# The attention front of an eight-core mixer and MLP: sums by trees on two engines, overlap added by TensorE

## The chip, the cores and the metric

The kernel runs on the eight NeuronCores of one Trainium2 chip. Each core works on its own two tiles of 128 rows, and no core waits for another. The metric is device microseconds of the slowest core, the median of several executions. A profiled execution gives one trace per core.

## What is computed

The reference has two parts. With x and a context c of shape (8, 256, 512), seen as 32 heads of 8 rows:

```python
# part 1, for each batch entry b and head h, i and j over the head's 8 rows, l along 512
kv  = c[i, l] * c[j, l]
y   = causal_convolution(kv, ssm_kernel[h])[l] + kv * D[h]
out = sum over i of y[i, j, l] * layernorm(x)[i, l]
x   = x + tanh(g_xattn) * out
# part 2, six blocks on layernorm(x)
h = gelu(x @ W1[i].T + B1[i])
x = h @ W2[i].T + B2[i] + x          # then a layernorm with gain and offset, but for the last block
# result: x + tanh(g_ffn) * (what the six blocks gave)
```

kv is symmetric in i and j, so only pairs with a distance up to 4 (cyclic within the head) are convolved.

## The kernel before, in words

The front (part 1) works on tiles A and B of a core. A tile holds two heads (h = 0, 1) of all eight batch entries, 8 rows each. PE turns the context and the normalised x (`turn_context`, `turn_q`), so that positions lie on the partitions (four blocks `lt` of 128). POOL and DVE form the pairs (`far_pairs`, `near_pairs`, with squares by ACT), and PE convolves them with a Toeplitz matrix of taps (`conv`, L483): block `lt` takes `lt + 1` matmuls of 288 columns. The skip weight D is added to the first block of taps by `add_skip` (L862), and the convolution of a head waits for it.

The work is cut into eight units: unit = 4 T + 2 h + piece, where piece 0 holds the blocks (0, 3) and piece 1 the blocks (1, 2). For each unit DVE multiplies the convolution in PSUM by q (`products`, L871), which leaves eight terms of 176 elements in one of three `prod` buffers. Then the eight terms are added (`add_up`). POOL does it by halving, 704, 352 and 176 elements; DVE by one `tensor_reduce`. `SUMMED_BY` (L116) says who does which unit. The terms of 11 positions overlap the 8 rows of a head: DVE's `fold` (L902) adds the three positions that run over, and ACT (tile A) or DVE (tile B) copies the other five. The result `mixT` is turned back by PE (`turn_out`, L514), and `add_mix` adds it to x. `norm(0, X)` normalises the result, PE turns it (`turn(0, X)`, L523), and part 2 begins.

In part 2 a product with W1 is an `up`, one with W2 a `down`. The order on PE is written out by `steps(L)` (L69). In block 0 it is: five ups of tile A, down(0) of A, turn_out(B), up, down(1), up, down(2) to down(4), turn(0, B), down(5), down(6), the ups of B, and then both tiles together. Weights are split in two parts each: ACT rounds the high part, and `split_lo` (L366) on POOL or DVE subtracts it from the weight. `hidden_lo` (L376) does the same for the hidden values. down(0) waits for the split of piece 0 of W2 and for the first `hidden_lo`. The pieces 0 to 3 of W2 (`EARLY_SPLITS`) are split during the front.

Each engine runs its instructions in the order in which they are written, and the engines wait for each other by semaphores. `link` makes an instruction wait for the one before it on the same engine. `keep_warm(n)` (L585) issues n matmuls of the identity that nobody reads; each, like every full float32 matmul, makes two records in the trace, a transpose only one. Loads are issued by SP in the order written, but for the skip vector, which POOL issues.

## Time and profile before

| | |
|---|---|
| median of 3 runs | 341.61 us (341.43 to 341.72) |
| the profiled execution | 341.98 us, span of its slowest core 339.0 us |
| PE busy | 317.0 us, 94% of the span |
| DVE busy | 237.4 us, 70% |
| ACT busy | 193.0 us, 57% |
| POOL busy | 104.8 us, 31% |

The profile is of one execution, on the slowest of the cores (core 4). Times are in microseconds from the start of its span. PE is TensorE's matmuls, DVE VectorE, ACT ScalarE, POOL GpSimd, SP the engine that issues loads. Busy time of PE is that of records, which overlap a little. The granted clock is a share of 2.4 GHz: 0.50 is 1.2 GHz. In a line of an engine's order of time, the bracket gives how long the engine stood idle before it and what released it.

### The profile page before, as it was taken

The numbers are of one execution on the slowest core, as the hardware profiler recorded it, in microseconds if no ns is written. First come the engines' busy times: TensorE is split into PE (matmuls) and PEld (weight loads), VectorE is DVE, ScalarE is ACT, GpSimd is POOL, SyncE is SP. The second block draws the span as 40 slices with busy tenths as digits, with TensorE's granted clock in tenths as the row PEclk, the third lists the DMA queues.
The fourth block names the chain that finished last, engine by engine and source line by source line (L and its number), as shares of the span: only waits on it lengthen the run. The fifth ranks groups of instructions, "written<-read, shape, count | busy, mean of one in ns | idle before, by whom it ended". The sixth has DMA issues, their size and how long they took to land.

```text
span 339.0 us, 5455 instructions; the slowest of 8 cores (336.1 to 339.0 us)
## 1 busy us (share of the span) xinstructions
PE 317.0 (94%) x1984; PEld 278.6 (82%) x1984; DVE 237.4 (70%) x389; ACT 193.0 (57%) x380; POOL 104.8 (31%) x119
## 2 busy tenths in 40 slices
PE   5596867999999999999999999999999999998995
PEld 5374667989888899889999889998898998897984
DVE  3669997786467969369974579773599754799411
ACT  3056041687527959059884179781499750797420
POOL 3478473400019300048000084000390000794000
PEclk9599895999999999999999999999999999999999
DMA  7991003477951599703799205998137894065001
GB/s 146 308 261 70 1 0 124 132 228 263 262 204 29 208 276 309 260 7 126 249 296 338 80 10 207 257 326 241 49 126 245 270 313 135 0 219 155 2 0 62
DMA packets 11289, 57.56 MB, mean 170 GB/s; under 512 B 1792, under 2 KB 1792, under 8 KB 5120
## 3 DMA queue, kind: packets, MB, share of 16 engines
q1 hardware_dynamic: 11232, 57.22, 53.3%
q8 instruction: 16, 0.26, 0.3%
q0 software_dynamic: 32, 0.00, 0.3%
q14 instruction: 9, 0.07, 0.1%
HBM read 56.70 MB, written 0.52 MB: 169 GB/s over the span
## 4 chain that ended last, share of the span: by engine, by line
PE 81%; DVE 9%; DMA 4%; issue 2%; POOL 1%; ACT 1%; POOLq 0%; DVEq 0%
PE ps L581 13%; PE ps L583 12%; PE ps L582 12%; PE ps L554 10%; PE ps L566 10%; PE ps L567 9%; PE ps L568 9%; PE ps L508 3%; DMA skip_sb<-skip 3%; DVE summed L898 2%; DMA w_raw<-w 2%; PE ps L532 1%; DVE w_lo L370 1%; DVE prod L883 1%; DVE prod L886 1%
## 5 line engine op out<-in xcount | busy, mean ns | idle before, releaser
L566 PE MATMUL ps<-xT_hi,w_hi 128*128 128x256 f32 x296 | 82.6, 279 | 1.5 <-DVE w_lo L370 1.1
L567 PE MATMUL ps<-xT_lo,w_hi 128*128 128x256 f32 x296 | 82.0, 277 | 0.0
L568 PE MATMUL ps<-xT_hi,w_lo 128*128 128x256 f32 x296 | 82.0, 277 | 0.0
L689 ACT ACTIVATE h_hi<-ps,b 128x256 fp32r<-128x256 f32 (+1 forms) x118 | 51.8, 439 | 51.0 <-PE ps L568 28.4
L566 PEld LDWEIGHTS ps<-xT_hi,w_hi 128*128 128x128 f32 x296 | 55.6, 188 | 6.9 <-issue 3.9
L777 POOL TENSOR_SCALAR var_eps<-mv 128x1 f32<-128x1 f32 x12 | 3.5, 291 | 185.1 <-DVE mv L931 185.1
L370 DVE TENSOR_TENSOR w_lo<-w_raw,w_hi 128x1024 fp32r<-128x1024 f32 x40 | 55.2, 1381 | 6.7 <-ACT w_hi L674 6.0
L567 PEld LDWEIGHTS ps<-xT_lo,w_hi 128*128 128x128 f32 x296 | 55.7, 188 | 2.6
L568 PEld LDWEIGHTS ps<-xT_hi,w_lo 128*128 128x128 f32 x296 | 55.6, 188 | 0.0
L385 DVE TENSOR_TENSOR h_lo<-ps,h_hi 128x256 fp32r<-128x256 f32 (+1 forms) x101 | 37.9, 379 | 22.9 <-ACT ps L690 22.8
L554 PEld LDWEIGHTS ps<-xT_full,w_raw 128*128 128x128 f32 x352 | 43.3, 197 | 3.6 <-issue 1.7
L554 PE MATMUL ps<-xT_full,w_raw 128*128 128x128 f32 x352 | 44.4, 283 | 0.4 <-DVE prod L890 0.4
L674 ACT ACTIVATE w_hi<-w_raw 128x1024 fp32r<-128x1024 f32 x40 | 42.8, 1071 | 2.4 <-DMA w_raw<-w 2.4
L690 ACT ACTIVATE ps<-ps,b 128x256 f32<-128x256 f32 (+1 forms) x101 | 42.8, 423 | 0.0
L581 PE MATMUL ps<-w_hi_a,h_hi 128*128 128x512 f32 x96 | 40.5, 422 | 0.9 <-DVE h_lo L385 0.9
L581 PE MATMUL ps<-w_hi_b,h_hi 128*128 128x512 f32 x96 | 38.2, 398 | 0.0
L582 PE MATMUL ps<-w_lo_a,h_hi 128*128 128x512 f32 x96 | 38.2, 398 | 0.0
L583 PE MATMUL ps<-w_hi_a,h_lo 128*128 128x512 f32 x96 | 38.0, 396 | 0.0
L583 PE MATMUL ps<-w_hi_b,h_lo 128*128 128x512 f32 x96 | 37.8, 393 | 0.0
L582 PE MATMUL ps<-w_lo_b,h_hi 128*128 128x512 f32 x96 | 37.5, 391 | 0.0
L370 DVE TENSOR_TENSOR w_lo_b<-w_raw,w_hi_b 128x1024 fp32r<-128x1024 f32 x24 | 30.4, 1266 | 9.0 <-ACT w_hi_b L674 8.4
L370 DVE TENSOR_TENSOR w_lo_a<-w_raw,w_hi_a 128x1024 fp32r<-128x1024 f32 x22 | 31.4, 1429 | 4.1 <-ACT w_hi_a L674 3.7
(91 smaller groups left out, 463.7 us busy)
## 6 DMA issues: line engine op xcount, KB each, us to landing
w_raw<-w SPq DMA_DIRECT2D x48, 1024.0 KB, 7.7
vec_b<-bias SPq DMA_DIRECT2D x6, 256.0 KB, 11.6
vec_gamma<-gamma SPq DMA_DIRECT2D x5, 256.0 KB, 9.0
vec_beta<-beta SPq DMA_DIRECT2D x5, 256.0 KB, 9.6
lags<-taps SPq DMA_DIRECT2D x4, 256.0 KB, 8.4
ca<-ctx_in SPq DMA_DIRECT2D x2, 256.0 KB, 6.1
y<-x SPq DMA_DIRECT2D x2, 256.0 KB, 8.3
mixed_out<-base SPq DMA_DIRECT2D x2, 256.0 KB, 2.1
```

The lines of the kernel that those rows point to most:

```text
L370: eng.tensor_tensor(flat(lo), flat(raw), flat(hi).bitcast(F32), ALU.subtract).then_inc(w_lo_ready[split_engine(item)], 1)
L385: eng.tensor_tensor(h_lo[:, t, c], full, h_hi[:, t, c].bitcast(F32), ALU.subtract).then_inc(h_ready[lo_engine(L, t, who)], 1)
L554: last = pe.matmul(ps[:, bank, 0:P], w1_raw[:, (t // 4) % 2, t % 4, c * P:(c + 1) * P], xT_full[:, c, cols(who)], start=(c == 0), stop=(c ...
L566: pe.matmul(acc_h, hi, xT_hi[:, c, :], start=(c == 0), stop=False)
L567: pe.matmul(acc_h, hi, xT_lo[:, c, :], start=False, stop=False)
L568: last = pe.matmul(acc_h, lo, xT_hi[:, c, :], start=False, stop=(c == LC - 1))
L581: pe.matmul(acc, h_hi[:, t, rows], hi, start=(t == 0), stop=False)
L582: pe.matmul(acc, h_hi[:, t, rows], lo, start=False, stop=False)
L583: pe.matmul(acc, h_lo[:, t, rows], hi, start=False, stop=(t == NH - 1)).then_inc(down_done, 1)
L674: act.activation(flat(hi), flat(raw), ACT.Copy).then_inc(w_hi_ready, 1)
L689: act.activation(h_hi[:, t, c], source, ACT.Gelu, bias=bias)
L690: act.activation(into, source, ACT.Gelu, bias=bias).then_inc(gelu_done, 1)
```

## The change

- The engines that add up alternate: POOL takes units 0, 2, 4, 6 and DVE 1, 3, 5, 7.
- DVE adds by halving as POOL does, with a scratch that is also the later `vec_gamma` and `vec_beta`. The last step on either engine (`last_sums`) writes straight into `mixT`: the eight positions of the head into one half, the three that run over into another. `fold`, `mix_copied` and ACT's copies go.
- `turn_out` adds the two halves: for each of four blocks two matmuls by the identity, accumulated, in place of one transpose.
- Convolution results have four places in PSUM (`Y_BANKS`) and not two.
- Only the gaps of `prod` are cleared, not whole buffers.
- x of each tile is loaded ahead of the taps; the skip vector is loaded by ACT.
- The first normalisation: POOL takes the power, DVE the rest. `add_skip` of the heads 1 to 3 stands between the products. `first_stats(A)`, pairs and `first_rstd` come first on DVE.
- More `keep_warm`: 9 and 14 in place of 5 and 3. `turn_q(A)` stands ahead of the last matmul of the convolution of unit 0. `turn(0, A)` comes after the last convolution.
- The split of piece 0 of W2 stands on POOL behind `add_up(6)`, and that of piece 1 is DVE's, behind `add_up(7)`.
- In `norm`, small instructions with two tensors become `tensor_scalar`.

```diff
-    SUMMED_BY = ("pool", "pool", "dve", "dve", "pool", "dve", "pool", "dve")
+    SUMMED_BY = ("pool", "dve", "pool", "dve", "pool", "dve", "pool", "dve")
+    Y_BANKS = (0, 2, 6, 0, 4, 2, 0, 4)
...
-        if item in EARLY_SPLITS:
-            return "dve" if item[2] >= 2 else "pool"
+        if item == EARLY_SPLITS[0]:
+            return "pool"
...
+        vec_both = sb("vec_both", [P, 2, D])
+        vec_gamma, vec_beta = vec_both[:, 0, :], vec_both[:, 1, :]
+        halves_dve = free_view(vec_both, 0, [[1, BUF // 2]])
...
+            mixT = sb("mixT", [P, 2, NT, LC, P], F32, scope)
...
+        def y_before(unit):
+
+            return next((m for m in range(unit - 1, -1, -1) if Y_BANKS[m] == Y_BANKS[unit]), None)
...
+        def last_sums(eng, unit, both):
 
             T, h, (lt0, lt1) = unit // 4, unit // 2 % 2, PIECES[unit % 2]
-            return free_view(mixT, (T * LC + lt0) * P + h * NB * R + first,
-                             [[(lt1 - lt0) * P, 2], [R, NB], [1, count]])
+            into = (T * LC + lt0) * P + h * NB * R
+            for over, first, count in ((0, 0, R), (1, R, SPAN - R)):
+                last = eng.tensor_tensor(free_view(mixT, over * NT * LC * P + into,
+                                                   [[(lt1 - lt0) * P, 2], [R, NB], [1, count]]),
+                                         free_view(both, first, [[NB * SPAN, 2], [SPAN, NB], [1, count]]),
+                                         free_view(both, ROW + first, [[NB * SPAN, 2], [SPAN, NB], [1, count]]), ALU.add)
+            return last
+
+        def clear_gaps(eng, slot):
+
+            at = slot * BUF
+            eng.memset(free_view(prod, at + R, [[SPAN, TERMS * 2 * NB], [1, SPAN - R]]), 0.0).then_inc(prod_zero, 1)
+            eng.memset(free_view(prod, at + (ND + 1) * ROW, [[SPAN, (ND - 1) * 2 * NB], [1, SPAN - R]]), 0.0
+                       ).then_inc(prod_zero, 1)
...
+            sp.dma_start(ca[:, A, :], ctx_in[A]).then_inc(dma_c[A], 16)
+            sp.dma_start(y1[:, A, :], x[A]).then_inc(dma_x[A], 16)
+            load_lags(0)
+            sp.dma_start(ca[:, B, :], ctx_in[B]).then_inc(dma_c[B], 16)
+            sp.dma_start(y1[:, B, :], x[B]).then_inc(dma_x[B], 16)
+            load_lags(1)
...
-                if s == 0 and unit == 4 * NT - 2:
+                if s == 0 and y_before(unit) is not None:
+                    pe.wait_ge(y_used, y_before(unit) + 1)
+                elif s == 0 and Y_BANKS[unit] == C_BANK:
                     pe.wait_ge(cT_ready, NT)
                     pe.wait_ge(qT_ready, NT)
-                elif s == 0 and unit >= 2:
-                    pe.wait_ge(y_used, 4 * NT - 3 if unit == 4 * NT - 1 else unit - 1)
...
             def turn_out(T):
-                pe.wait_ge(mix_ready, 4 * (T + 1))
-                pe.wait_ge(mix_copied, 4 * (T + 1))
+                pe.wait_ge(gap_zero, 1)
+                for eng in ("pool", "dve"):
+                    pe.wait_ge(terms_summed[eng], SUMMED_BY[:4 * (T + 1)].count(eng))
                 if T:
                     pe.wait_ge(xT_act, HALF * norm_no(0, A))
                 for c in range(LC):
-                    last = pe.transpose(ps_o[:, c * P:(c + 1) * P], mixT[:, T, c, :], ident[:])
+                    for over in (0, 1):
+                        last = pe.matmul(ps_o[:, c * P:(c + 1) * P], mixT[:, over, T, c, :], ident[:],
+                                         start=(over == 0), stop=(over == 1))
                 last.then_inc(out_turned, 1)
...
             keep_warm(5)
+            keep_warm(4)
             turn_context(A)
-            keep_warm(3)
+            keep_warm(14)
             conv(A, 0, 0)
-            conv(A, 0, 3)
-            turn_q(A)
+            conv(A, 0, 3, before_last=lambda: turn_q(A))
             turn_context(B)
...
-            conv(B, 1, 2, before_last=lambda: turn(0, A))
+            conv(B, 1, 2)
+            turn(0, A)
...
+            act.dma_start(skip_sb[:], bass.AP(tensor=skip.tensor, offset=0, ap=[[0, P], [1, HEADS]])
+                          ).then_inc(dma_skip, 16)
...
-            for unit in range(4):
-                act.wait_ge(terms_summed[SUMMED_BY[unit]], sum_no(unit))
-                over = SPAN - R
-                act.activation(mix_rows(unit, over, R - over), sum_rows(unit, over, R - over), ACT.Copy
-                               ).then_inc(mix_copied, 1)
...
+            def first_power(T):
+                link(pool.tensor_scalar(ln1[:, T, 0:1], mv1[:, T, 1:2], EPS, None, ALU.add))
+                pool.tensor_tensor(ln1[:, T, 2:3], ln1[:, T, 0:1], half_power[:], ALU.pow).then_inc(power1, 1)
...
-            pool.memset(prod[:, 1], 0.0).then_inc(prod_zero, 1)
-            first_rstd(A)
-            first_rstd(B)
+            clear_gaps(pool, 1)
+            pool.memset(free_view(mixT, NT * LC * P + SPAN - R, [[R, NT * LC * 2 * NB], [1, 2 * R - SPAN]]), 0.0
+                        ).then_inc(gap_zero, 1)
+            first_power(A)
+            first_power(B)
             pool_pairs(B, 0)
             add_up(0)
-            add_up(1)
             pool_pairs(B, 1)
-            split_lo(pool, EARLY_SPLITS[0])
+            add_up(2)
             variance_power(0, A)
             add_up(4)
             add_up(6)
+            split_lo(pool, EARLY_SPLITS[0])
             hidden_lo(pool, 0, 0, A)
             hidden_lo(pool, 0, 1, A)
-            split_lo(pool, EARLY_SPLITS[1])
             for L in range(NL):
...
+            def first_rstd(T):
+
+                dve.wait_ge(power1, T + 1)
+                ve, tmp, power, nmr = [ln1[:, T, i:i + 1] for i in range(4)]
+                link(dve.tensor_scalar(tmp, power, ve, power, ALU.mult, ALU.mult))
+                link(dve.tensor_scalar(tmp, tmp, -0.5, 1.5, ALU.mult, ALU.add))
+                link(dve.tensor_scalar(power, power, tmp, None, ALU.mult))
+                dve.tensor_scalar(nmr, mv1[:, T, 0:1], power, -1.0, ALU.mult, ALU.mult).then_inc(rstd1, 1)
...
-                dve.tensor_reduce(free_view(summed, unit * ROW, [[1, ROW]]),
-                                  free_view(prod, (unit % PROD_SLOTS) * BUF, [[1, ROW], [ROW, TERMS]]), AX_X, ALU.add
-                                  ).then_inc(terms_summed["dve"], 1)
-
-            def fold(unit):
-
-                dve.wait_ge(terms_summed[SUMMED_BY[unit]], sum_no(unit))
-                over = SPAN - R
-                dve.tensor_tensor(mix_rows(unit, 0, over), sum_rows(unit, 0, over), sum_rows(unit, R, over), ALU.add
-                                  ).then_inc(mix_ready, 1)
-                if unit // 4 == B:
-                    dve.tensor_copy(mix_rows(unit, over, R - over), sum_rows(unit, over, R - over)
-                                    ).then_inc(mix_copied, 1)
+                at, half = (unit % PROD_SLOTS) * BUF, BUF // 2
+                link(dve.tensor_tensor(halves_dve[:], free_view(prod, at, [[1, half]]),
+                                       free_view(prod, at + half, [[1, half]]), ALU.add))
+                link(dve.tensor_tensor(halves_dve[:, 0:half // 2], halves_dve[:, 0:half // 2],
+                                       halves_dve[:, half // 2:], ALU.add))
+                last_sums(dve, unit, vec_both).then_inc(terms_summed["dve"], 1)
...
-                link(dve.scalar_tensor_tensor(out=tmp, in0=var, scalar=EPS, in1=power, op0=ALU.add, op1=ALU.mult))
-                link(dve.tensor_scalar(tmp2, tmp, power, -0.5, ALU.mult, ALU.mult))
-                link(dve.scalar_tensor_tensor(out=rstd, in0=tmp2, scalar=1.5, in1=power, op0=ALU.add, op1=ALU.mult))
+                link(dve.tensor_scalar(tmp, power, var_eps[:], power, ALU.mult, ALU.mult))
+                link(dve.tensor_scalar(tmp2, tmp, -0.5, 1.5, ALU.mult, ALU.add))
+                link(dve.tensor_scalar(rstd, tmp2, power, None, ALU.mult))
...
-            dve.memset(prod[:, 0], 0.0).then_inc(prod_zero, 1)
-            dve.memset(prod[:, 2], 0.0).then_inc(prod_zero, 1)
+            clear_gaps(dve, 0)
+            clear_gaps(dve, 2)
             first_stats(A)
-            add_skip(0)
             dve.wait_ge(cT_ready, 1)
             far_pairs(dve, A, 0)
-            for lt in range(LC):
+            near_pairs(dve, A, 0, 0, 0).then_inc(pairs_first, 1)
+            first_rstd(A)
+            add_skip(0)
+            for lt in range(1, LC):
                 near_pairs(dve, A, 0, lt, 0).then_inc(pairs_first, 1)
             first_stats(B)
-            add_skip(1)
-            add_skip(2)
-            add_skip(3)
             for lt in range(LC):
                 near_pairs(dve, A, 1, lt, 1)
             far_pairs(dve, A, 1).then_inc(pairs_first, 1)
-            dve.wait_ge(prod_zero, PROD_SLOTS)
+            first_rstd(B)
+            dve.wait_ge(prod_zero, 2 * PROD_SLOTS)
             dve.wait_ge(qT_ready, 1)
             products(0)
+            add_skip(1)
             products(1)
+            add_up(1)
             products(2)
-            add_up(2)
+            add_skip(2)
             products(3)
             add_up(3)
-            fold(0)
-            fold(1)
-            fold(2)
-            fold(3)
+            add_skip(3)
             dve.wait_ge(qT_ready, 2)
             products(4)
             add_mix(A)
             norm(0, A, lambda: products(5))
+            add_up(5)
             products(6)
-            add_up(5)
             products(7)
-            fold(4)
-            fold(5)
             add_up(7)
-            fold(6)
-            fold(7)
+            split_lo(dve, EARLY_SPLITS[1])
             add_mix(B)
             norm(0, B, lambda: split_lo(dve, EARLY_SPLITS[2]))
```

## Rows read from the trace of the kernel before

**Rows 1.** Cores and their spans: the fastest core.

```profile
core 7: 336.1 us, clock 0.984
```

**Rows 2.** Stretches: us, busy of PE, PEld, DVE, ACT, POOL, clock, DMA share, GB/s.

```profile
12.40:15.50 3.10, 3.06 (x7) 2.23 (x8) 3.06 (x11) 0.00 (x0) 1.09 (x3) 0.50 1.03 360
...
31.40:52.80 21.40, 13.52 (x72) 10.74 (x72) 21.13 (x45) 4.39 (x13) 12.46 (x13) 0.87 0.09 23
...
52.80:57.00 4.20, 4.19 (x17) 3.91 (x18) 2.74 (x4) 0.63 (x2) 1.19 (x2) 0.50 0.32 137
...
103.00:158.00 55.00, 54.91 (x368) 49.04 (x368) 40.48 (x61) 36.33 (x73) 19.38 (x17) 1.00 0.55 178
```

**Rows 3.** Landings by tile: x (y1), context (ca), then the skip vector.

```profile
DMA to landing us min/median/max: 6.4/8.3/10.1
...
DMA to landing us min/median/max: 2.6/6.1/9.6
...
DMA to landing us min/median/max: 9.4/9.4/9.4
```

**Rows 4.** SP in order of time: start, us, instruction.

```profile
2.58 0.43 SPq L429 DMA_DIRECT2D ca<-ctx_in  x1
3.06 0.83 SPq L432 DMA_DIRECT2D y<-x  x1
```

**Rows 5.** DVE in order of time, start of the front: start, us, instruction, idle before.

```profile
11.41 0.35 DVE L868 SCALAR_TENSOR_TENSOR lags<-anti,skip_sb,lags 128x128 f32<-128x128 f32 x1 [2.42 <-DMA skip_sb<-skip]
...
14.80 1.16 DVE L351 TENSOR_TENSOR pairs<-cT 128x192 f32<-128x192 f32 x4
...
18.66 0.43 DVE L883 TENSOR_TENSOR prod<-ps,qT 128x256 f32<-128x256 f32 x1 [2.49 <-ACT qT L632]
```

**Rows 6.** DVE in order of time, sums and norm of tile A.

```profile
31.26 2.34 DVE L906 TENSOR_TENSOR mixT<-summed 128x48 f32<-128x48 f32 x4
...
38.03 1.26 DVE L937 SCALAR_TENSOR_TENSOR ln<-mv,ln 128x1 f32<-128x1 f32 x1
39.33 0.21 DVE L938 TENSOR_SCALAR ln<-ln 128x1 f32<-128x1 f32 x1
...
41.12 0.41 DVE L883 TENSOR_TENSOR prod<-ps,qT 128x256 f32<-128x256 f32 x1
...
42.57 2.59 DVE L898 TENSOR_REDUCE summed<-prod 128x176 f32<-128x1408 f32 x1
...
46.90 2.40 DVE L909 COPY mixT<-summed 128x80 f32<-128x80 f32 x1
```

**Rows 7.** POOL in order of time.

```profile
15.19 1.18 POOL L763 TENSOR_SCALAR ln<-ln 128x1 f32<-128x1 f32 x1
...
23.48 0.94 POOL L788 TENSOR_TENSOR halves<-halves 128x352 f32<-128x352 f32 x1
...
30.83 2.35 POOL L370 TENSOR_TENSOR w_lo_a<-w_raw,w_hi_a 128x1024 fp32r<-128x1024 f32 x1
...
42.73 1.69 POOL L786 TENSOR_TENSOR halves<-prod 128x704 f32<-128x704 f32 x1 [1.82 <-DVE prod L890]
...
49.19 0.46 POOL L385 TENSOR_TENSOR h_lo<-h_full,h_hi 128x128 fp32r<-128x128 f32 x1
```

**Rows 8.** PE in order of time.

```profile
1.69 2.50 PE L588 MATMUL ps<-ident 128*128 128x128 f32 x10 [1.69 <-POOL ident L817]
...
12.45 4.78 PE L508 MATMUL ps<-pairs,lags 128*128 128x288 f32 x10 [6.12 <-DVE pairs L351]
...
17.93 5.08 PE L508 MATMUL ps<-pairs,lags 128*128 128x288 f32 x20
...
52.81 1.08 PE L520 MATMUL ps<-ident,mixT 128*128 128x128 f32 x4 [4.41 <-DVE mixT L906]
...
60.13 0.60 PE L532 MATMUL ps<-ident,xn 128*128 128x128 f32 x4
```

**Rows 9.** The chain that ended last: one step of down(1).

```profile
55.60 0.43 PE ps L581
```

More of the change, by code:

```diff
@@ L258, in mixer_mlp_kernel @@
         ps = ctx.enter_context(nc.psum_tensor("ps", [P, 8, 512], F32))
-        Y_BANK, C_BANK, Q_BANK, O_BANK, S_BANK = 0, 4, 5, 6, 7
+        C_BANK, Q_BANK, O_BANK, S_BANK = 4, 5, 6, 7
         ps_o, ps_s = ps[:, O_BANK, :], ps[:, S_BANK, :]
-        T_BANK, T_BANK_DVE, ACC_BANKS = O_BANK, C_BANK, (S_BANK, Y_BANK)
-        def y_bank(unit):
-            return {4 * NT - 2: C_BANK, 4 * NT - 1: Y_BANK}.get(unit, Y_BANK + 2 * (unit % 2))
+        T_BANK, T_BANK_DVE, ACC_BANKS = O_BANK, C_BANK, (S_BANK, 0)
+        def y_before(unit):
+            return next((m for m in range(unit - 1, -1, -1) if Y_BANKS[m] == Y_BANKS[unit]), None)
         def bank_view(bank, offset, dims):
@@ L426, in load_lags @@
                                                     ap=[[1, P], [1, D]])).then_inc(dma_lags[h], 16)
-            for T in range(NT):
-                sp.dma_start(ca[:, T, :], ctx_in[T]).then_inc(dma_c[T], 16)
-                if T == 0:
-                    load_lags(0)
-                sp.dma_start(y1[:, T, :], x[T]).then_inc(dma_x[T], 16)
-                if T == 0:
-                    load_lags(1)
+            sp.dma_start(ca[:, A, :], ctx_in[A]).then_inc(dma_c[A], 16)
[4 more added lines that the diff above has]
+            load_lags(1)
             load_lags(2)
@@ L507, in conv @@
                         pe.wait_ge(pairs_first, mt + 1)
-                    last = pe.matmul(ps[:, y_bank(unit) + s, 0:PAIRS],
+                    last = pe.matmul(ps[:, Y_BANKS[unit] + s, 0:PAIRS],
                                      lags[:, 2 * T + h, (lt - mt) * P:(lt - mt + 1) * P], pairs[:, 2 * T + h, mt, :],
@@ L754, in _ @@
             link = linker(pool, pool_chain)
-            def first_rstd(T):
+            def first_power(T):
                 pool.wait_ge(stats1, T + 1)
-                mean, var = mv1[:, T, 0:1], mv1[:, T, 1:2]
-                ve, tmp, rstd, nmr = [ln1[:, T, i:i + 1] for i in range(4)]
-                link(pool.tensor_scalar(ve, var, EPS, None, ALU.add))
-                link(pool.tensor_tensor(rstd, ve, half_power[:], ALU.pow))
-                link(pool.tensor_scalar(tmp, ve, rstd, rstd, ALU.mult, ALU.mult))
-                link(pool.tensor_scalar(tmp, tmp, -0.5, 1.5, ALU.mult, ALU.add))
-                link(pool.tensor_tensor(rstd, rstd, tmp, ALU.mult))
-                pool.tensor_scalar(nmr, mean, rstd, -1.0, ALU.mult, ALU.mult).then_inc(rstd1, 1)
+                link(pool.tensor_scalar(ln1[:, T, 0:1], mv1[:, T, 1:2], EPS, None, ALU.add))
+                pool.tensor_tensor(ln1[:, T, 2:3], ln1[:, T, 0:1], half_power[:], ALU.pow).then_inc(power1, 1)
             def pool_pairs(T, h):
@@ L788, in add_up @@
                 link(pool.tensor_tensor(halves[:, 0:half // 2], halves[:, 0:half // 2], halves[:, half // 2:], ALU.add))
-                pool.tensor_tensor(free_view(summed, unit * ROW, [[1, ROW]]), halves[:, 0:ROW],
-                                   halves[:, ROW:2 * ROW], ALU.add).then_inc(terms_summed["pool"], 1)
+                last_sums(pool, unit, halves).then_inc(terms_summed["pool"], 1)
             def residual(L, X):
@@ L881, in products @@
                     p_at = (unit % PROD_SLOTS) * BUF + s * NB * SPAN
-                    bank = y_bank(unit)
+                    bank = Y_BANKS[unit]
                     dve.tensor_tensor(free_view(prod, p_at, [[ROW, ND], [SPAN, NB], [1, R]]),
```

15 lines of the change are left out of this document (3 added, 12 removed).

## The prediction, made before the changed kernel was built

> **What bounds the kernel now.** I read the cores first [rows 1], then a table of stretches [rows 2], then the landings and each engine in order of time up to 62 us [rows 3 to 9]. In a middle layer (103 to 158 us) PE is busy 54.91 of 55.00 us at clock 1.00 [rows 2], and nothing in the diff touches that work: only the front can move. From 31.4 to 52.8 us DVE is busy 21.13 of 21.40 us and PE 13.52: DVE bounds the front, with products, sums and folds, and PE stands 4.41 us before it can turn the mix of tile B at 52.81 [rows 8]. From there PE is the bound again, at clock 0.50 at first. So I take the start of turn(0, B), 60.13 [rows 8], as the mark: behind it the order of work is unchanged, 278.9 us of the span follow, and the weight loads there are issued on PE's progress and move along. A gain at the mark is a gain at the end. The profiled execution took 341.98 us (span 339.0), the median of the runs shown is 341.61: I sum against 341.98 and take off 0.37.
>
> **Start, up to the first products.** x of tile A now goes ahead of the first taps. Two loads issued one after the other, ca and x of tile B, landed at 2.58 + 9.6 = 12.2 and 3.06 + 10.1 = 13.2 [rows 3, 4]: a place is worth 1 us, so x of A lands near 7 instead of 8. PE runs 18 warm-up records before it turns the context instead of 10, which took 2.50 us [rows 8]: the context is ready some 1.8 us later, just when the statistics of A are done, and hides behind them. The reciprocal root on POOL and the four small instructions now on DVE (0.24 us each, from the pitch of L938 [rows 6]) give add_skip(0) at 10.4 to 10.7.
> The skip vector held add_skip(0) back until 11.41 [rows 5]. It is now issued by ACT behind its table load, near 2.2. By its own row, 9.4 us over POOL's queue [rows 3], it would land at 11.6; by the fastest load shown, 2.6 us (the low end of ca), at 4.8. I take it to be in time, nearer the second, since the loads that it competes with are those of before and POOL's software queue isn't used; if not, +0.6 us.
> The Trainium skill (DMA: Bandwidth & Descriptors, section Queues, rings and completion order) says that each DMA engine serves its queues in turn, packet by packet. By that a tiny load on a queue of its own lands early; the row of POOL's queue shows 9.4 us for just such a load, so the trace doesn't bear it out.
> PE idled 6.12 us before the first convolution and ran ten records in 4.78 us at clock 0.50, where twenty took 5.08 later [rows 2, 8]. Now 28 more records fill the wait up to 9.7, so I take full clock: 2.4 us instead of 4.8, and q of tile A ready near 14. But DVE isn't there. x of B lands one place earlier, 12.2; then statistics (0.9), the pairs of head 1 (1.16 + 0.2 [rows 5]), POOL's power held back by them to 15.3, four small instructions: first products at 16.3 instead of 18.66 [rows 5]. 2.4 us won.
>
> **The sums.** Products of a unit keep 1.45 us (41.12 to the reduction at 42.57 [rows 6]). A tree on DVE replaces a reduction of 2.59. The trace has no tree there. From the slope between 1024 and 128 elements of DVE additions (1.2 and 0.29 us) its steps of 704, 352, 128 and 48 elements take 0.89, 0.52, 0.29 and 0.19, with links 1.8 us alone; the lower end is this, the upper end this plus one POOL instruction at each handover (+3). POOL's tree is 1.69 + 0.94 + 0.46 [rows 7] and 0.25 for the overlap, with gaps 3.45, about as before. DVE's folds and copies go: 2.34 us for the first four, 2.40 for one copy [rows 6], 1.2 for the rest.
> The price is a port. L906's four folds took 2.34 us behind POOL's split (30.83 to 33.18), L937 on one element 1.26 beside POOL's addition, the copy L909 2.40 until POOL's split at 46.87 was over, POOL's L763 on one element 1.18 behind DVE's pairs. The reduction at 42.57 ran beside POOL's L786 at 42.73 and neither was longer than elsewhere [rows 6, 7]. So the change puts instructions that exclude POOL's in place of one that doesn't, and each link of a tree hands the port over. I take a block at every handover, since four of the five rows do.
> The Trainium skill (SBUF — State Buffer, section Who interferes with whom) has this as a rule: a vector instruction with two SBUF inputs and a GpSimd one that reads SBUF exclude each other for a whole instruction, a tensor_reduce never does. It speaks against the change; the trace agrees with it, by the 2.34 and the 2.59 us above.
> By that: products(1), add_skip(1) to 19.4, tree(1) to 23.0; products(2), add_skip(2), products(3) to 26.35, tree(3) to 30.2 (3.6 and 3.9 us instead of 1.8). PE idles some 1.7 us before units 2 and 4, which wait for add_skip, at no cost: the trees are later anyway. turn_out(A) is 8 full matmuls, 16 records of 0.11 instead of 4: 30.2 to 31.95. add_mix, statistics, products(5), norm: xn(A) at 36.6, where it was 41.2. tree(5) beside add_up(4) to 40.0, products(6) to 41.35, add_up(6) beside tree(7) to 46.1. The sums stand at 46.4, before at 52.6. With no block at all add_up(6) ends near 40.2.
>
> **What is late next.** The change also moves POOL's split_lo of w2 piece 0 from 30.83 [rows 7] to behind add_up(6), and the first two hidden_lo follow it. PE's order is five ups, down(0), then turn_out(B), and down(0) needs both. So it starts at 46.1 + 2.36 + 0.46 = 48.9, where it ran at 47.5 before; turn_out(B) is queued behind it, and add_mix(B) on DVE behind that. PE has idled since 43.5, 5.4 us. After idles of 6.12 and 4.41 us its clock was 0.50, and 4.2 us after the restart at 52.81 still [rows 2, 8]. At that level down(0) takes 3 x 0.43 [rows 9] = 1.3, and the 16 records 0.22 each (0.88 us for four, 52.81 to the next group at 53.69) = 3.5, with the drain 3.7, instead of 1.1. Tile B's mix is turned at 48.9 + 1.3 + 3.7 = 53.9. Before it was 53.9: the 6.2 us of the sums are given back whole.
> What is left: xn(B) was ready at 59.0; three one-element instructions in tensor_scalar form save 0.15, so 58.9. PE needed 6.4 us from 53.69 to 60.13, most of them at half clock; with the restart 3.9 us earlier the clock rises near 54 and it needs 4.5, so it waits for xn. turn(0, B) starts at 58.9 instead of 60.13: 1.2 won, 341.98 - 1.2 = 340.8, on the median's scale 340.4.
> At nothing I cost: ACT's four copies (nobody is queued behind them but later work of ACT), the shorter memsets (DVE waits for x after them), SP's load of the third quarter of w2 (it waits for the splits of pieces 0 and 1, as before near 49 us, and is used after the mark), and the norms of later layers, which PE covers (0.09 us idle in 55; uncovered 0.15 us each).
>
> **Rivals.** (a) The handovers cost half or nothing: the trees meet less, or POOL doesn't get in between linked instructions. For it: L938 ran its 0.21 us beside POOL [rows 6]; against it the stretched rows. Half: down(0) at 46, turn(0, B) at 56, 337.5 us. Nothing: down(0) at 43.0, PE hardly idle before it, down and turn 2.4 us at full clock, xn 5.0 later: 50.5 to 53, so 332 to 334.5. (b) Slower, by one mechanism: the moved split is the gate and comes later still. DVE's own split of piece 1 (1.2 us, two SBUF inputs) is ready within 0.3 us of POOL's; if it gets the port first, and POOL has lost 0.6 to a late skip vector, down(0) is at 50.7. It decides from 50.1 on, where turn(0, B) is no earlier than 60.13. At 50.7 it is 60.7, and a late x of B on the slowest core (cores differ by 2.9 us [rows 1]) adds up to 1: 341.9 to 343, I say 342.6. Against it: POOL's split stands right behind its own add. (c) The change shortens the sums, but nothing passes the gate, down(0) at 50.1: 341.6.
>
> **Chances.** Forecast 0.42 (own range 338.9 to 341.9), (a) 0.28, (b) 0.20, (c) 0.10. A measurement tells about 0.2% (0.7 us) from no change. The forecast's case gives 0.34 faster, 0.06 same, 0.02 slower; with the others faster 0.62, same 0.16, slower 0.22. Range 335.0 to 342.8: it leaves out the best of (a) and a little of (b).
>
> **What would show it.** Start: first convolution at clock 1.00, products near 16.3. Blocks: tree steps of 704 elements well over 0.89 us; all at 0.9 would prove (a). Gate: PE's longest wait ahead of L581, released by POOL, not ahead of turn_out. Clock: 16 records of 0.21 us there. I am wrong if a sum releases turn_out(B), or if POOL's split starts before 44 us.

## The result, and the profile after

The changed kernel took 344.41 us (median of 4 runs, 343.87 to 344.88) against 341.67 for the kernel before in the same comparison: ratio 1.0077, 95% interval 1.0054 to 1.0099. It is slower by 0.8%, where 340.4 was forecast and the range ended at 342.8. The profiled execution took 344.71 us, its slowest core (core 0) 342.9 us from first to last instruction; before it was 341.98 and 339.0. In some executions one die ran at a lower clock and took some 5% longer: the medians below may include such executions, while the ratios and the single executions named leave them out.

The page of the changed kernel: the span, and the group of PE with the longest waits (at the end of the line: idle before it, by whom most of it ended).

```profile
span 342.9 us, 5567 instructions; the slowest of 8 cores (338.2 to 342.9 us)
...
L592 PE MATMUL ps<-w_hi_a,h_hi 128*128 128x512 f32 x96 | 40.5, 422 | 10.2 <-POOL h_lo L394 6.6
```

The page names one culprit, POOL's `h_lo` in the front (6.6 of 10.2 us), and with it one would stop at the front. That gate was in the forecast. The other 3.7 us, which are waits for DVE, were not. Stretches of the same core (columns as in [rows 2]):

```profile
10.00:14.00 4.00, 3.46 (x20) 2.70 (x19) 3.90 (x14) 1.45 (x3) 1.02 (x2) 1.00 1.00 239
24.20:27.40 3.20, 3.20 (x7) 2.29 (x8) 3.13 (x8) 1.73 (x2) 3.12 (x3) 0.51 0.85 306
49.60:54.60 5.00, 4.97 (x20) 4.71 (x21) 0.00 (x0) 0.00 (x0) 0.71 (x2) 0.50 0.61 210
...
103.00:158.00 55.00, 53.52 (x349) 46.92 (x349) 41.59 (x60) 35.77 (x71) 17.23 (x17) 1.00 0.54 170
```

The last line answers to that of [rows 2]: PE was busy 54.91 of 55.00 us there and now is for 53.52, at the same full clock, in layers that were to stay as they were. From 31.4 to 52.8 us DVE is busy for 16.11 us instead of 21.13, as the change intended.

Where the time sits is read from the record of one transpose, `turn(L, X)`. From 55 us on the first of its records is `turn(0, B)`, the mark of the prediction, the last belongs to `turn(5, B)`: "60.3 to 296.1" holds the five layers between. First the kernel after on core 0, then the kernel before on core 4, each from the view of one line's instructions:

```profile
L543 PE MATMUL ps<-ident,xn x44: 270/273/329, 60.3 to 296.1; 128*128 128x128 f32 x44
```

```profile
L532 PE MATMUL ps<-ident,xn x44: 271/272/277, 60.1 to 292.0; 128*128 128x128 f32 x44
```

The mark stands where it stood (60.26 against 60.13 [rows 8]; over the eight cores its mean moved from 59.1 to 58.6, so 0.6 us earlier, 1.2 were forecast). The five layers take 235.8 us instead of 231.9: **3.9 us, more than the whole loss**. The rest behind them is 46.8 instead of 47.0, so 3.7 us are lost behind the mark. The two rows are of different cores, but the other cores agree: over all eight, the five layers take 235.7 us on average instead of 231.6.

**What is behind the 3.9.** PE's waits behind 100 us, kernel after (in all, times, longest):

```profile
PE ps L592 <- DVE h_lo L394: 3.7, 5, 0.7
```

Five waits of 0.73 us, one a layer, always ahead of the first `down(A)` behind `turn(L, B)`. The last of them stands behind `turn(5, B)`, outside the five layers:

```profile
300.73 0.47 PE L592 MATMUL ps<-w_hi_a,h_hi 128*128 128x512 f32 x1 [0.73 <-DVE h_lo L394]
```

Before, the trace has a single one, of 0.93 us at 306.42, in the last layer too. So the sum of the five, 3.7 us, is equal to the loss only by chance. The 3.9 us of the five layers are four waits (from `turn(L, B)` to `turn(L + 1, A)` the four stretches together take 2.8 us more) and the longer norms: from `turn(L, A)` to `turn(L, B)` it is 6.25 us instead of 6.05, five times, 1.0 us. The first stretch, up to `turn(1, A)`, takes 0.1 us more. Behind `turn(5, B)`, 0.73 us in place of 0.93 gives back 0.2.

Now the two vector engines ahead of one such wait, in order of time, kernel after on core 0 (L943 makes xn, L955 `xT_lo` of A and of B; POOL's L806 is the multiply in `residual`):

```profile
102.49 0.27 DVE L940 TENSOR_SCALAR ln<-ln,var_eps 128x1 f32<-128x1 f32 x1 [0.80 <-POOL ln L781]
...
103.24 0.76 DVE L943 TENSOR_SCALAR xn<-base,mv,ln 128x512 f32<-128x512 f32 x1
103.26 0.46 POOL L394 TENSOR_TENSOR h_lo<-h_full,h_hi 128x128 fp32r<-128x128 f32 x1 [0.29 <-ACT h_full L702]
...
105.22 1.27 POOL L806 TENSOR_TENSOR base<-xn,vec_both 128x512 f32<-128x512 f32 x1
105.39 3.32 DVE L955 TENSOR_TENSOR xT_lo<-xT_full,xT_hi 128x512 fp32r<-128x512 f32 x2
...
108.64 0.28 DVE L394 TENSOR_TENSOR h_lo<-ps,h_hi 128x128 fp32r<-128x128 f32 x1
```

And the same place of the kernel before, core 4:

```profile
102.20 0.16 DVE L937 SCALAR_TENSOR_TENSOR ln<-mv,ln 128x1 f32<-128x1 f32 x1 [0.80 <-POOL ln L778]
...
102.84 0.55 DVE L940 TENSOR_SCALAR xn<-base,mv,ln 128x512 f32<-128x512 f32 x1
102.97 0.74 POOL L385 TENSOR_TENSOR h_lo<-h_full,h_hi 128x128 fp32r<-128x128 f32 x1 [0.28 <-ACT h_full L690]
...
104.89 0.68 DVE L952 TENSOR_TENSOR xT_lo<-xT_full,xT_hi 128x512 fp32r<-128x512 f32 x1
105.02 1.68 POOL L804 TENSOR_TENSOR base<-xn,vec_gamma 128x512 f32<-128x512 f32 x1
105.75 1.50 DVE L952 TENSOR_TENSOR xT_lo<-xT_full,xT_hi 128x512 fp32r<-128x512 f32 x1 [0.17 <-ACT xT_hi L709]
...
107.17 0.28 DVE L385 TENSOR_TENSOR h_lo<-ps,h_hi 128x128 fp32r<-128x128 f32 x1
```

Read the starts in pairs. The three small instructions of `norm`, in their new form, take 0.75 us to the start of xn (102.49 to 103.24) instead of 0.64. Before, xn starts 0.13 ahead of POOL's second `h_lo`, and `xT_lo` of A 0.13 ahead of POOL's multiply; POOL waits (0.74 instead of 0.46, 1.68 instead of 1.27) and `xT_lo(A)` takes its 0.68. After, POOL's `h_lo` is first in effect (0.46, and xn is drawn out to 0.76), its multiply starts 0.17 ahead of `xT_lo(A)`, and the two `xT_lo` take 3.32 us instead of 2.18. `h_lo` on DVE is queued behind them and PE behind `h_lo`. The order of two engines at a shared port has turned. The rows show the turn; that a tenth of a microsecond caused it is what the experiments test.

The front of the kernel after, PE in order of time:

```profile
10.68 2.21 PE L516 MATMUL ps<-pairs,lags 128*128 128x288 f32 x8 [0.54 <-DVE lags L878]
...
24.11 6.78 PE L516 MATMUL ps<-pairs,lags 128*128 128x288 f32 x20 [2.06 <-issue]
30.73 1.95 PE L530 MATMUL ps<-ident,mixT 128*128 128x128 f32 x16
...
49.63 0.77 PE L592 MATMUL ps<-w_hi_a,h_hi 128*128 128x512 f32 x1 [5.83 <-POOL h_lo L394]
...
51.05 3.62 PE L530 MATMUL ps<-ident,mixT 128*128 128x128 f32 x16
...
58.79 0.47 PE L592 MATMUL ps<-w_hi_a,h_hi 128*128 128x512 f32 x1 [0.75 <-POOL h_lo L394]
...
60.26 0.60 PE L543 MATMUL ps<-ident,xn 128*128 128x128 f32 x4
```

And DVE and POOL there:

```profile
18.30 1.73 DVE L909 TENSOR_TENSOR vec_both<-prod 128x704 f32<-128x704 f32 x1
19.36 1.47 POOL L791 TENSOR_TENSOR halves<-halves 128x352 f32<-128x352 f32 x1
20.06 1.14 DVE L911 TENSOR_TENSOR vec_both<-vec_both 128x352 f32<-128x352 f32 x1
...
36.51 0.78 DVE L943 TENSOR_SCALAR xn<-y,mv,ln 128x512 f32<-128x512 f32 x1
...
45.75 2.34 POOL L379 TENSOR_TENSOR w_lo_a<-w_raw,w_hi_a 128x1024 fp32r<-128x1024 f32 x1
45.77 3.39 DVE L379 TENSOR_TENSOR w_lo_a<-w_raw,w_hi_a 128x1024 fp32r<-128x1024 f32 x1
48.05 2.27 POOL L394 TENSOR_TENSOR h_lo<-h_full,h_hi 128x128 fp32r<-128x128 f32 x3
```

The gate is the forecast one: POOL's split starts at 45.75, its `h_lo` behind it releases `down(0)` at 49.63, and `turn_out(B)` runs its 16 records at clock 0.50 in 3.62 us, where those of tile A took 1.95.

There is a second place at half clock. Ahead of the convolution of unit 4 PE idles for 2.06 us. The profile names no releaser; by the code it waits for `add_skip(2)`, which ends at 23.90. Then the 20 records of that head take 6.78 us, at clock 0.51, and `turn_out(A)` is queued behind them: it starts at 30.73, though the sums of A stood at 28.5. Core 2 of the same execution idled 0.80 us there, its clock stayed at 1.00, and it took 1.7 us less:

```profile
23.22 5.09 PE L516 MATMUL ps<-pairs,lags 128*128 128x288 f32 x20 [0.80 <-issue]
```

Five of the eight cores (0, 1, 3, 6, 7) have the 6.78 us, and their marks stand at 58.8 to 60.3; those of the other three at 56.7 to 57.7. The idle time alone doesn't decide it: with the same 2.05 us cores 2 and 6 of the first experiment below kept their clock.

### The profile page after: what moved, and what is told of

It reads as the page before. It is cut to its first block, busy times and chain, and to the rows that moved or that the text cites. A ratio compares the mean times of both kernels' runs of the same rounds, so it can differ in the third digit from the quotient of the medians.

```text
span 342.9 us, 5567 instructions; the slowest of 8 cores (338.2 to 342.9 us)
## 1 busy us (share of the span) xinstructions
PE 323.0 (94%) x2038; PEld 284.3 (83%) x2038; DVE 242.5 (71%) x400; ACT 192.4 (56%) x376; POOL 100.1 (29%) x115
## 3 DMA queue, kind: packets, MB, share of 16 engines
q1 hardware_dynamic: 11232, 57.22, 52.8%
## 4 chain that ended last, share of the span: by engine, by line
PE 78%; DVE 12%; DMA 3%; POOL 3%; issue 2%; ACT 1%; SPq 0%
PE ps L592 13%; PE ps L594 12%; PE ps L593 12%; PE ps L577 9%; PE ps L579 9%; PE ps L578 9%; PE ps L565 5%; PE ps L516 5%; DVE xT_lo L955 5%; PE ps L543 2%; DMA y<-x 2%; DMA w_raw<-w 2%; PE ps L530 2%; DVE w_lo L379 1%; DVE xT_full L950 1%
## 5 line engine op out<-in xcount | busy, mean ns | idle before, releaser
L379 DVE TENSOR_TENSOR w_lo<-w_raw,w_hi 128x1024 fp32r<-128x1024 f32 x40 | 53.9, 1349 | 8.0 <-ACT w_hi L686 7.2
L592 PE MATMUL ps<-w_hi_a,h_hi 128*128 128x512 f32 x96 | 40.5, 422 | 10.2 <-POOL h_lo L394 6.6
L565 PEld LDWEIGHTS ps<-xT_full,w_raw 128*128 128x128 f32 x352 | 42.2, 193 | 3.8 <-issue 2.8
L565 PE MATMUL ps<-xT_full,w_raw 128*128 128x128 f32 x352 | 43.3, 278 | 0.9 <-ACT xT_full L709 0.9
L379 DVE TENSOR_TENSOR w_lo_a<-w_raw,w_hi_a 128x1024 fp32r<-128x1024 f32 x23 | 35.7, 1554 | 4.8 <-ACT w_hi_a L686 4.7
L592 PE MATMUL ps<-w_hi_b,h_hi 128*128 128x512 f32 x96 | 38.1, 397 | 0.0
L379 DVE TENSOR_TENSOR w_lo_b<-w_raw,w_hi_b 128x1024 fp32r<-128x1024 f32 x24 | 29.3, 1221 | 5.6 <-ACT w_hi_b L686 5.0
```

What stands on the lines that cost most here:

```text
L379: eng.tensor_tensor(flat(lo), flat(raw), flat(hi).bitcast(F32), ALU.subtract).then_inc(w_lo_ready[split_engine(item)], 1)
L565: last = pe.matmul(ps[:, bank, 0:P], w1_raw[:, (t // 4) % 2, t % 4, c * P:(c + 1) * P], xT_full[:, c, cols(who)], start=(c == 0), stop=(c ...
L592: pe.matmul(acc, h_hi[:, t, rows], hi, start=(t == 0), stop=False)
```

## The experiments

In this section each kernel is told as an edit of one of the two. "Five layers" is the span of the turn rows as above.

**The norm's old forms in the kernel after.** Does the loss hang on three instructions?

```diff
-                link(dve.tensor_scalar(tmp, power, var_eps[:], power, ALU.mult, ALU.mult))
-                link(dve.tensor_scalar(tmp2, tmp, -0.5, 1.5, ALU.mult, ALU.add))
-                link(dve.tensor_scalar(rstd, tmp2, power, None, ALU.mult))
+                link(dve.scalar_tensor_tensor(out=tmp, in0=var, scalar=EPS, in1=power, op0=ALU.add, op1=ALU.mult))
+                link(dve.tensor_scalar(tmp2, tmp, power, -0.5, ALU.mult, ALU.mult))
+                link(dve.scalar_tensor_tensor(out=rstd, in0=tmp2, scalar=1.5, in1=power, op0=ALU.add, op1=ALU.mult))
```

> The changed kernel with the three small norm instructions of all layers in their old form (two scalar_tensor_tensor, one tensor_scalar). Theory 1 (order at the port): the new forms make xn 0.1 us later, POOL's residual instruction gets ahead of DVE's xT_lo, and each of five layers loses 0.75 to 0.95 us; so this kernel gains 3.7 to 4.6 us on the changed one, 340.0 to 340.7, and the layer period (turn(L,A) to turn(L+1,A)) is back at 47.0 us. Theory 2 (something of the front reaches into the layers: the shared scratch, the phase of POOL or of loads): no change, 344.4, period 47.9.

Measured: 341.64 us, ratio to before 0.9994 [0.9976, 1.0013]. The five layers of core 4 take 231.8 us, and the five waits are gone. So the whole loss behind the mark hangs on these forms, and the rest of the change, with its four places, its trees and its accumulated turn, is worth nothing measurable as it is ordered. The total gained less than expected, 2.8 us and not 3.7 to 4.6: the edit puts the old forms into the first layer too, and over the cores the mark moves from a mean of 58.6 to 60.0.

**The converse: the kernel before with the new forms everywhere.**

> The kernel before with the new forms of the three small norm instructions alone. Theory 1: 3.7 to 4.6 us slower than before, 345.4 to 346.3, with five stalls of 0.73 us ahead of the second down of tile A. Theory 2: no change, 341.7.

Measured: 344.0 us, ratio 1.0051 [1.0025, 1.0077]. All five waits of 0.73 us appear (five layers: 236.6 us on core 4), as expected. But the total is 1.4 us below the expected range: the front gained. A row of core 3, beside L937 of [rows 6], which took 1.26 us on one element:

```profile
37.05 0.27 DVE L937 TENSOR_SCALAR ln<-ln,var_eps 128x1 f32<-128x1 f32 x1
```

It runs through beside POOL's addition (36.62 to 38.29). The new form of that instruction has one tensor and two pointers to scalars, the old one had two tensors. So the same edit helps the front and harms the layers.

**The new forms in the first layer alone, kernel before.**

> The kernel before, with the new small instructions in the first layer's norm alone. Theory 1: DVE's first norm instruction no longer stands blocked by POOL (1.26 us in the row of before), the mark B0 comes 1 to 4 us earlier as it did with the new forms everywhere, and the later layers keep their period of 47.0 without waits: 341.6 - 2.4 = 339.2, range 338 to 340.5. Rival (what the first layer gains is given back because the order of the port in later layers depends on it): 341.6 or more.

Measured: ratio 0.9943 [0.9897, 0.9989]; the five executions behind it took 338.96 to 341.11 us. The five layers of core 4 take 231.1 us without the waits. Theory 1 holds, with times about the 339.2 expected and a little above the range, and half a per cent (interval 0.1 to 1.0) was to be had from three lines of the change.

**A delay with the old forms.** The kernel before, one more small instruction in each norm behind the first layer:

```diff
                 link(dve.scalar_tensor_tensor(out=rstd, in0=tmp2, scalar=1.5, in1=power, op0=ALU.add, op1=ALU.mult))
+                if L:
+                    link(dve.tensor_scalar(rstd, rstd, 1.0, None, ALU.mult))
```

> The kernel before, with one more linked small multiply by 1.0 in each norm from the second layer on (some 0.1 to 0.25 us), its forms unchanged. Theory 1 (it is the few tenths of a us by which xn comes later that flip the order at the port, whatever makes them): the five PE waits of about 0.7 us appear, period 47.8 to 48.1, 341.6 + 5 x 0.9 = 346, range 345 to 347. Rival (the form of the new instructions matters, not their length): only the longer norm is paid, 0.1 to 0.25 us at A and at B of five layers at most, 342 to 343.5, without waits of 0.7.

Measured: 344.65 and 346.63 us, ratio 1.0104 [1.0015, 1.0193]. Its DVE and POOL in order of time, core 4, and with them PE's waits:

```profile
102.40 0.15 DVE L941 TENSOR_SCALAR ln<-ln 128x1 f32<-128x1 f32 x1
102.60 0.68 DVE L942 TENSOR_SCALAR xn<-base,mv,ln 128x512 f32<-128x512 f32 x1
...
104.48 1.27 POOL L804 TENSOR_TENSOR base<-xn,vec_gamma 128x512 f32<-128x512 f32 x1
104.67 3.33 DVE L954 TENSOR_TENSOR xT_lo<-xT_full,xT_hi 128x512 fp32r<-128x512 f32 x2
```

```profile
PE ps L581 <- DVE h_lo L385: 3.7, 5, 0.7
```

0.20 us of delay (102.40 to 102.60) brings the whole picture of the kernel after: xn drawn out, POOL's multiply 0.19 ahead of `xT_lo`, which is at 3.33 for two, and five waits, 3.7 us. Over the cores the five layers take 235.6 us on average, as in the kernel after (235.7). So a delay is enough, with the old forms in place. This is the experiment that makes the cause a shown one, though for 0.20 us; the 0.11 us of the new forms comes with the forms.

**POOL's multiply of A waits for DVE.** If the order is the cause, setting it right must help:

```diff
+                if X == A:
+                    pool.wait_ge(xT_lo_ready, norm_no(L, A))
                 link(pool.tensor_tensor(into, xn[:, X, :], vec_gamma[:], ALU.mult))
```

> The kernel after, with POOL's residual multiply of A in every layer waiting until DVE has made xT_lo of A. Theory 1 (port order): POOL's multiply can no longer get the port ahead of DVE's xT_lo(A); xT_lo takes 0.7 us each instead of 3.3 for two, the PE wait of 0.73 us goes in all five layers and only the longer small instructions stay (0.2 us per layer): 344.4 - 5 x 0.73 = 340.8, range 340 to 341.6. Rival (the price only moves, as when POOL waited for B's xT_lo too): POOL's multiplies then meet DVE's next splits and a wait of similar size shows up elsewhere, 344 or more.

Measured: the waits of 0.73 us go, and the five layers of core 1 take 233.7 us. Over the eight cores it is 233.9 on average instead of 235.7, a gain of 1.8 us, where four waits of 0.73 in this stretch let 2.9 be expected; before it was 231.6. One execution is left to compare (344.63 us, above the expected range, its front late on core 5: mark at 61.4), so there is no ratio; the layers are what can be read. Core 1 in order of time:

```profile
103.54 0.68 DVE L957 TENSOR_TENSOR xT_lo<-xT_full,xT_hi 128x512 fp32r<-128x512 f32 x1
...
104.37 1.27 POOL L808 TENSOR_TENSOR base<-xn,vec_both 128x512 f32<-128x512 f32 x1 [1.09 <-DVE xT_lo L957]
104.40 1.79 DVE L957 TENSOR_TENSOR xT_lo<-xT_full,xT_hi 128x512 fp32r<-128x512 f32 x1 [0.17 <-ACT xT_hi L721]
...
106.11 0.28 DVE L394 TENSOR_TENSOR h_lo<-ps,h_hi 128x128 fp32r<-128x128 f32 x1
...
106.54 0.47 PE L592 MATMUL ps<-w_hi_a,h_hi 128*128 128x512 f32 x1
```

`xT_lo(A)` is whole again, 0.68. But `xT_lo(B)` asks 0.03 us behind the released multiply and waits all of it out: 1.79 instead of 1.50. `h_lo` starts 3.91 us behind `turn(1, B)` (102.20), where it was 3.56 before and 4.59 after, and `down(A)` follows it by 0.42 or 0.43 us in all three (before 107.17 to 107.60, after 108.64 to 109.06). So **before stood on the edge**: the equal distance says that PE's `down` came just as `h_lo` allowed there too, and a further tenth of a us in DVE's chain is then paid.

**POOL's residual waits for both `xT_lo`.** From the second layer on, ahead of `residual(L, A)`:

```diff
+                if L:
+                    pool.wait_ge(xT_lo_ready, norm_no(L, B))
                 residual(L, A)
```

> The changed kernel, new norm forms kept, but POOL's residual of layers 1 to 5 waits until DVE has written xT_lo of tile B. Theory 1: the port is free for xT_lo, which takes its 0.6 us twice and not 3.3, the five stalls go: 340 to 340.7. If the 0.1 us of the small instructions is itself the loss, about 343.5 (5 x 0.15 to 0.2 gained at most). Theory 2: no change.

Measured: 346.41 to 347.15 us, ratio to before 1.013 [1.008, 1.0181]; the kernel after took 343.87 to 344.88. It is slower still, where a gain was expected. Core 0 in order of time, and PE's waits:

```profile
101.51 0.68 DVE L957 TENSOR_TENSOR xT_lo<-xT_full,xT_hi 128x512 fp32r<-128x512 f32 x1
102.36 0.69 DVE L957 TENSOR_TENSOR xT_lo<-xT_full,xT_hi 128x512 fp32r<-128x512 f32 x1 [0.17 <-ACT xT_hi L721]
...
104.49 2.19 POOL L806 TENSOR_TENSOR base<-xn,vec_both 128x512 f32<-128x512 f32 x1
...
105.76 2.00 DVE L379 TENSOR_TENSOR w_lo_a<-w_raw,w_hi_a 128x1024 fp32r<-128x1024 f32 x1
```

```profile
PE ps L592 <- DVE h_lo L394: 3.9, 5, 0.9
PE ps L577 <- DVE w_lo L379: 1.2, 5, 0.4
```

Both `xT_lo` take 0.68 and the old wait is gone. But the next four instructions of POOL now meet DVE's weight splits, one blocking the other in turn, and the waits stand 13.9 us behind the turn, five of 0.9 and five smaller. The old waits went with the order at the port, as theory 1 says; the cure put its price elsewhere.

**The gate of the front.** Kernel after, split and first `hidden_lo` of POOL back ahead:

```diff
             add_up(2)
+            split_lo(pool, EARLY_SPLITS[0])
             variance_power(0, A)
             add_up(4)
-            add_up(6)
-            split_lo(pool, EARLY_SPLITS[0])
             hidden_lo(pool, 0, 0, A)
+            add_up(6)
             hidden_lo(pool, 0, 1, A)
```

> The changed kernel with the split of piece 0 back ahead of variance_power(0, A) on POOL, where POOL stood idle 6 us, and the first hidden_lo ahead of add_up(6). Theory G (gate): down(0) no longer waits for POOL behind its sums, turn_out(B) begins when the sums are there (46 us instead of 51), turn(0, B) comes 4 to 5.5 us earlier and the time falls by 3.5 to 5.5 us to 339 to 341. Rival: the sums themselves come later, as the split's 2.3 us blocks DVE's port, and the loads of W1 limit what follows: gain under 1.5 us.

Measured: 339.3 us, ratio 0.9905 [0.9875, 0.9935]. Core 0 (the latest of its cores, whose mark is at 56.1), PE in order of time:

```profile
45.92 0.47 PE L592 MATMUL ps<-w_hi_a,h_hi 128*128 128x512 f32 x1
...
48.49 2.02 PE L530 MATMUL ps<-ident,mixT 128*128 128x128 f32 x16 [1.63 <-DVE mixT L362]
```

`down(0)` no longer waits, `turn_out(B)` waits for a sum instead, and with PE idle for 1.6 us instead of 5.8 its 16 records run at clock 1.00 in 2.02 us instead of 3.62. Over the cores the mark moves from a mean of 58.6 to 53.0. The five waits of the layers stay, so the two causes are independent. What the prediction called "given back whole" was given back at this gate. A part of these 5.6 us may be the clock of the convolutions, which stayed at full on all eight cores here: 1.7 us on the five cores that had it low, at most 1.1 of the mean.

**Both cures together.** The kernel after with the early split, and the new forms in the first layer alone.

> The kernel after, with POOL's weight split p0 issued ahead of the row norm's power and its hidden_lo(0,0,A) ahead of the last tree add, and the norm's small instructions in their new form for the first layer alone (the old form from the second layer on). Theory 1 (the order in which DVE and POOL take the shared port in a layer's norms made the loss behind the front): front as in the run with the split early (its mark B0 at 52 to 56 us), layer period 47.0 and no PE wait of 0.73 us, so 339.3 - 5 x 0.9 = 334.8, range 333.8 to 336. Rival (the new form in the first layer shifts something that the later layers inherit): the waits of 0.73 us stay, 339.

Measured: 335.46 us, ratio 0.9791 [0.9688, 0.9894]; three executions behind it, at 333.68, 334.71 and 336.2. One row of core 0, beside those of the two kernels above:

```profile
L543 PE MATMUL ps<-ident,xn x44: 270/272/280, 53.1 to 285.4; 128*128 128x128 f32 x44
```

Mark at 53.1, five layers in 232.3 us: both gains are there in full. It is 2.1% faster than the kernel before (interval 1.1 to 3.1), and its executions are 7.6 us or more below those of the kernel after. The change had a faster kernel in it: one edit reached too many layers, and another moved the split too far back.

**What the port costs in the sums.** The kernel of the last experiment with one reduction in place of the tree's two halvings:

```diff
-                link(dve.tensor_tensor(halves_dve[:], free_view(prod, at, [[1, half]]),
-                                       free_view(prod, at + half, [[1, half]]), ALU.add))
-                link(dve.tensor_tensor(halves_dve[:, 0:half // 2], halves_dve[:, 0:half // 2],
-                                       halves_dve[:, half // 2:], ALU.add))
+                link(dve.tensor_reduce(free_view(vec_both, 0, [[ROW, 2], [1, ROW]]),
+                                       free_view(prod, at, [[half, 2], [1, ROW], [ROW, TERMS // 2]]), AX_X, ALU.add))
```

> The kernel of the run c_best, with DVE's two halving adds of each tree (704 and 352 elements, both inputs from SBUF) in one reduction over 1408 elements to two rows. It prices what the port costs in the sums. Theory 1 (the two-input adds of DVE and POOL hold each other up: 1.73 + 1.14 us on DVE where the same two adds take some 0.9 + 0.5 us unblocked, and 1.47 us for POOL's second add against 0.94): a reduction has one input and lets POOL run free, POOL's second add drops from 1.47 to about 0.95 us and DVE's stage is about 1408 elements x 1.04 ns (the pace of the 512-element one-input rows) = 1.5 us up to 2.6 us; two trees in the front give 0.5 to 1 us each at most, and the mark B0 (53.1 on core 0) comes 0.5 to 1.5 us earlier or stays, 334 to 335.5. Rival (the reduction's strided read makes it slower than the two blocked adds): DVE's stage 3 us or more, the first sums 1 us later, 336 to 337.

Measured: 334.93 us, ratio 0.9767 [0.9712, 0.9823], no difference from the last one (its interval holds it). DVE and POOL of core 0 in order of time:

```profile
18.26 2.60 DVE L909 TENSOR_REDUCE vec_both<-prod 128x352 f32<-128x1408 f32 x1
19.31 0.94 POOL L791 TENSOR_TENSOR halves<-halves 128x352 f32<-128x352 f32 x1
```

POOL's second addition falls from 1.47 to 0.94 us, so the port is what it waited for. The reduction takes 2.60 us against 2.90 for the two blocked adds of the first tree (18.30 to 21.20), while the same two adds took 1.5 us where POOL's work was nearly over (0.99 and 0.53, in the first experiment). That holds for the first tree alone: the two adds of the other three trees took 2.2 to 2.4 us, blocked in part, and the reduction 2.58 to 2.62. So beside POOL the port takes most of the gain of halving, and once more than all of it. On the whole time it makes no difference: on core 0 `turn_out(B)` waits for DVE's last sum in both, and starts at 45.70 here and at 45.49 in the run above.

## Why the prediction was wrong, point by point

- **The failed step: "the norms of later layers, which PE covers (0.09 us idle in 55; uncovered 0.15 us each)".** A busy PE was read as slack for DVE. But a busy PE doesn't say how far ahead its feeders are, and `h_lo` fed it with nothing to spare. So the first paragraph's "only the front can move" failed too: its reason, that nothing in the diff touches the layers, overlooks that `norm` is called in each. And the size was bounded by the instructions' own length, not by whom they would now meet. Measured: 3.7 us behind the mark (3.9 on the average of the cores), where the term stood at nothing and even uncovered at 0.15 us for each norm. The forms were taken to save 0.15 us a norm, from the pitch of one small instruction [rows 6]; the first of them, with two pointers to scalars, takes 0.27 us and the norm is 0.11 us longer. The delayed kernel shows that a delay alone, of 0.20 us, is enough.
- **The sum with the measured terms:** 340.8 forecast for the profiled execution; the mark 1.4 us later than 58.9; 282.6 us behind it instead of 278.9, 3.7; and 1.8 us around the span instead of 3.0, which takes off 1.2. Together 344.7, the 344.71 measured.
- **A second term at nothing: "PE idles some 1.7 us before units 2 and 4 ... at no cost".** The idle was 2.06 us before unit 4, and the clock fell behind it on five of eight cores, the slowest among them: 6.78 us for 20 records instead of 5.09. `turn_out(A)` then waited for PE and not for the trees, and the chain that ended last runs through these records. The cost is 1.7 us, and it hid that the trees were done 1.7 us earlier than forecast.
- **Mark at 58.9: missed by 1.4.** `down(0)` was put at 48.9, with one unblocked `h_lo` of 0.46. But DVE's split of piece 1, asking 0.02 us behind POOL's, got the port next (3.39 us in all), and POOL's three `h_lo` took 2.27 instead of 1.4: 49.63. That DVE's split stood there was in the text, as rival (b), yet only as one that could come first. The last 0.5 us: PE waited 0.75 at 58.79 for another `h_lo` of POOL, behind `variance_power`, and reached the turn by its own order 0.5 after xn was ready (59.01 + 0.76).
- **Start: right, and better than forecast.** First convolution at clock 1.00 at 10.68 (forecast 10.4 to 10.7), x of A there by 7.2, the skip vector in time. The first products came at 14.6, not 16.3: the statistics of B ran from 11.55, and POOL's power, put behind DVE's pairs, was done at 13.65 and not 15.3.
- **Sums: right in mechanism, their times in part by luck.** tree(1) took 3.6 us (18.30 to 21.93), forecast 3.6, tree(3) 3.1, forecast 3.9, so that the sums of A stood at 28.5, forecast 30.2. xn(A) still came at 36.5, forecast 36.6, because the half clock above took the gain back: on core 2 it came 2.6 us earlier, of which 0.9 is its earlier start. Sums done at 45.9, forecast 46.4, rests on the same luck. The mechanism is shown: POOL's addition took 1.47 us beside the tree and 0.94 beside the reduction. By the Trainium skill (SBUF — State Buffer, section Who interferes with whom) a vector operation with two SBUF inputs and a GpSimd one that reads SBUF exclude each other while a reduction doesn't; the two numbers agree.
- **Gate, and the clock behind it: right.** PE's longest wait was ahead of L592, released by POOL. 16 records took 3.62 us at clock 0.50 (forecast 3.5), and the kernel with the early split shows what the gate hid: 339.3 us against 344.41.
- **Rivals.** None names the layers. (c), that the change shortens the sums and nothing passes the gate, is near what the front came to (0.6 us at the mark, between its nothing and the forecast's 1.2). That its 341.6 was measured once the layers were mended (341.64) is partly luck, since that kernel has the old forms in the first layer too. (b) had the right sign for another reason.

What stays open: why xn waits for POOL's `h_lo` when the two start within 0.02 us, and which of the two had asked first; the rows give starts, not requests. Where xn is the one that waits, it ends 0.28 us behind the end of POOL's instruction (103.72 to 104.00), so of its 0.55 us only about that part needs the port, by this estimate. Nor was it tried to give DVE's chain slack in the kernel before, or to move `add_skip(2)` forward so that PE doesn't idle before unit 4.

## What to carry to other kernels

Where a stage is full on one engine, list what feeds it with nothing to spare, and price an edit in that chain by the order in which it meets the other engines, not by its own length: here 0.11 us of longer norm cost 0.9 us a layer (47.0 us from `turn(L, A)` to the next became 47.9). When an edit sits in a helper that several stages call, try it in each stage by itself; here it gained in the first and lost in the other five. An idle time put down at no cost has to be priced by the clock that follows it as well. And a shorter sum is worth nothing while a moved instruction gates the next matmul: look at what stands between the new end and its first user.

## What the runs showed of the hardware

- **Who asks first holds the other for a whole instruction, at 0.1 to 0.2 us of difference.** `xT_lo` of 512 elements took 0.68 us ahead of POOL's multiply and 1.5 to 1.8 behind one. "Issue order, not op shape, decides who blocks", says the Trainium skill (SBUF — State Buffer, section Who interferes with whom), and the delayed kernel, whose forms are the old ones, agrees (3.33 us for two `xT_lo` instead of 2.18).
- **One source can be enough to wait.** xn is a `tensor_scalar` of 512 fp32 elements with one tensor, and it took 0.55 us ahead of POOL's `h_lo` and 0.68 to 0.79 behind it; POOL's `h_lo` 0.74 behind xn and 0.46 otherwise. The Trainium skill (SBUF — State Buffer, section Who interferes with whom) counts `tensor_scalar` among the operations that can take the shared ports, and the rows agree. The forms on one element didn't wait (0.27 beside POOL's addition).
- **Pointers to scalars aren't free.** On one element, a `tensor_scalar` with two constants took 0.15 us, with one pointer 0.21, with two 0.27; the form with two tensors and a constant 0.16.
- **The clock can fall in the middle of the convolutions.** PE had idled 2.06 us on core 0 of the kernel after, and a stretch of 3.2 us behind it ran at 0.51, that is at 1.2 GHz; on cores 2, 4 and 5, with 0.80, 1.58 and 1.10 us of idle, the clock stayed at 1.00. Cores 2 and 6 of the first experiment kept it with 2.05 us.
